# Gated cross-attention block with routed experts: row gathers six ahead, gate logits from uncentred rows, second expert bias added by VectorE

### What is the reference?

```python
x = x + tanh(g_xattn) * attention(layernorm(x), ctx, ctx, mask)     # 2048 rows of 256, 16 heads, 64 keys
# feed-forward, on z = layernorm(x), no gain and no bias
logits = z @ w_gate + b_gate                                         # 8 experts
route_p, route_idx = max(softmax(logits)), argmax(softmax(logits))
h = relu(z @ W1[e] + b1[e])                                          # 256 -> 1024
y = h @ W2[e] + b2[e]                                                # 1024 -> 256, only e = route_idx counts
x = x + tanh(g_ffn) * y * route_p
```

### What does the change do?

The rows gathered ahead go from four to six. The gathers start after the first index table instead of both. The gate logits come from x1 as it is, and the mean times the column sums of the gate matrix is subtracted afterwards; TensorE makes the sums once, in step 3. TensorE turns tokens before heads in each step except one. The second bias leaves the matmul chain of the expert stage: SyncE reads the slot's expert into a register, loads that expert's bias row to all partitions, three buffers in turn, and VectorE adds it in a pass of its own. ScalarE no longer makes `select`.

```diff
-AHEAD = 4
+AHEAD = 6
+BIASES = 3
@@ sync
+            experts = [sp.alloc_register(f"bias_of_{n}") for n in range(2)]
+            sp.wait_ge(slots_ready, SLOT_TABLES)
+            sp.wait_ge(w2_lo_made, TILES)
+            for a in range(SLOTS):
+                sp.reg_load(experts[a % 2], slot_ei[0:1, a:a + 1])
+                e = sp.snap(experts[a % 2], min_val=0, max_val=E - 1)
+                wait_past(sp, y_ready, a - BIASES + 1)
+                sp.dma_start(bias_rows[:, a % BIASES, :], b2[bass.ds(e, 1), :].rearrange("e d -> (e d)").partition_broadcast(P)
+                             ).then_inc(bias_loaded[a % BIASES], 16)
@@ gpsimd
-            pool.wait_ge(idx_ready, 2)
+            pool.wait_ge(idx_ready, 1)
             ...
             for g in range(AHEAD):
                 gather_gate(g)
+            pool.wait_ge(idx_ready, 2)
@@ scalar, step3
-                if slot(a + 2):
-                    nc.scalar.activation(select[:, a + 2, :], c16_sb[0:BROWS, H_ONE:H_ONE + P], ACT.Copy,
-                                         scale=slot_is[:, bass.ds(a + 2, 1)])
@@ vector, step
+                    if tile(i - 2):
+                        dve.wait_ge(turned_x, i + 3)
                     nc.vector.scalar_tensor_tensor(
                         x1_now[:, :], ps_out[:, 0:D], tanh_g[:, 0:1], x_sb[:, i - 1, :],
                         ALU.mult, ALU.add).then_inc(x1_made, 1)
...
-                    if tile(i - 2):
-                        dve.wait_ge(turned_x, i + 3)
-                    dve.wait_ge(x1_aggr, i)
-                    nc.vector.tensor_scalar(xc[:, :], x1_now[:, :], x1_mv[:, i - 1, 0:1],
-                                            None, ALU.subtract).then_inc(xc_ready, 1)
...
+                    if i == 3:
+                        dve.wait_ge(sums_made, 1)
+                        nc.vector.tensor_copy(wg_sums[:, :], ps_sums).then_inc(sums_ready, 1)
@@ vector, routing
+            link(route, nc.vector.tensor_tensor(r_a[:, :, :], by_tile(x1_mv[:, :, 0]), by_expert(wg_sums[:, :]),
+                                                ALU.mult))
             dve.wait_ge(std2_ready, 1)
             link(route, nc.vector.tensor_tensor(r_b[:, :, :], by_tile(r_t[:, :]), by_expert(bg_sb[:, :]), ALU.mult))
+            link(route, nc.vector.tensor_tensor(r_b[:, :, :], r_b[:, :, :], r_a[:, :, :], ALU.subtract))
@@ vector, step3
-                    nc.vector.scalar_tensor_tensor(y_rows[odd], ps_y[odd][:, 0:D], gate_p[:, bass.ds(a, 1)],
+                    dve.wait_ge(bias_loaded[a % BIASES], (a // BIASES + 1) * 16)
+                    wait_past(dve, y_ready, a)
+                    nc.vector.scalar_tensor_tensor(y_sum[:, :], bias_rows[:, a % BIASES, :], WSC * WSC,
+                                                   ps_y[odd][:, 0:D], ALU.mult, ALU.add).then_inc(y_summed, 1)
+                    dve.wait_ge(y_summed, a + 1)
+                    nc.vector.scalar_tensor_tensor(y_rows[odd], y_sum[:, :], gate_p[:, bass.ds(a, 1)],
                                                    residual[:, a, :], ALU.mult, ALU.add
                                                    ).then_inc(y_ready, 1)
@@ tensor, step
+                if i == TILES:
+                    turn_heads()
+                    turn_tokens()
+                else:
+                    turn_tokens()
+                    turn_heads()
@@ tensor, before step 3
+                    pe.wait_ge(attn_made, i)
+                    for c in range(DC):
+                        mm = pe.matmul(ps_sums, ones, wg_sb[:, c, :], start=(c == 0), stop=(c == DC - 1))
+                    mm.then_inc(sums_made, 1)
@@ tensor, step3
-                    pe.matmul(y, select[:, a, :], b12_rows[:, F:F + D], start=True, stop=False)
```

More of the change, by code:

```diff
@@ L58 @@
 SHIFT = 4
+SLOT_TABLES = 2
+BIASES = 3
 LOW = (TILES - 1) | NONE
@@ L85, in flamingo_block @@
 def flamingo_block(nc, x, ctx, mask_col, gates, wq, wk, wv, wo, bias_cols, b_o,
-                   w_gate, b_gate, w1, w2, b12, c32, c16, out):
+                   w_gate, b_gate, w1, w2, b12, b2, c32, c16, out):
     x1_dram = nc.dram_tensor("x1_rows", (N, D), F32, kind="Internal").ap()
@@ L152, in flamingo_block @@
         k_t = rows[:, 0:2 * D].rearrange("p (c b k) -> p c b k", c=DC, b=B)
+        bias_rows = w_raw(CHUNKS - 1, 1, 1)[:, 0:BIASES * D].rearrange("p (n d) -> p n d", d=D)
         y_rows = [rows[:, (n + 2) * D:(n + 3) * D] for n in range(2)]
@@ L164, in flamingo_block @@
         xn = sb("xn", [P, D])
-        xc = sb("xc", [P, D])
+        wg_sums = sb("wg_sums", [P, E])
         xt_pair = sb("xt_pair", [P, 2, DC, P])
@@ L196, in flamingo_block @@
         slot_e = sb("slot_e", [P, SLOTS])
-        slot_is = sb("slot_is", [BROWS, SLOTS])
+        y_sum = sb("y_sum", [P, D])
         slot_ei = sb("slot_ei", [P, SLOTS], I32)
@@ L217, in flamingo_block @@
         b12_rows = sb("b12_rows", [BROWS, F + D], BF16)
-        select = stage[0:BROWS, SLOTS * D:].bitcast(BF16)[:, 0:SLOTS * P].rearrange(
-            "p (a t) -> p a t", t=P)
         slot_16 = sb("slot_16", [BROWS, SLOTS], BF16)
@@ L243, in flamingo_block @@
         ps_logits = ps_pv[:, LOGIT:LOGIT + TILES * E].rearrange("p (t e) -> p t e", e=E)
+        ps_sums = ps_pv[:, LOGIT + TILES * E:LOGIT + (TILES + 1) * E]
         ps_rank = ps_q[:, 0:(TILES + 1) * E].rearrange("p (t e) -> p t e", e=E)
@@ L323, in flamingo_block @@
         x1_aggr = sem("x1_aggr")
-        xc_ready = sem("xc_ready")
+        sums_made = sem("sums_made")
+        sums_ready = sem("sums_ready")
         x1_stored = sem("x1_stored")
@@ L358, in flamingo_block @@
         y_ready = sem("y_ready")
+        y_summed = sem("y_summed")
+        bias_loaded = [sem(f"bias_loaded{n}") for n in range(BIASES)]
         scattered = [sem(f"scattered{n}") for n in range(2)]
@@ L471, in _ @@
             sp.wait_ge(prob_stored, 16)
+            experts = [sp.alloc_register(f"bias_of_{n}") for n in range(2)]
[7 more added lines that the diff above has]
+                             ).then_inc(bias_loaded[a % BIASES], 16)
+            for n in range(BIASES):
+                sp.wait_ge(bias_loaded[n], 16 * ((SLOTS + BIASES - 1 - n) // BIASES))
         @block.gpsimd
@@ L562, in _ @@
             pool.wait_ge(x1_made, TILES)
-            pool.indirect_dma_start(residual[:, AHEAD, :], None, x1_dram,
+            pool.indirect_dma_start(residual[:, SLOTS - 1, :], None, x1_dram,
                                     bass.IndirectOffsetOnAxis(ap=idx_in[:, 0:1], axis=0)
@@ L703, in step @@
                     keys_to_sbuf()
-                if i == 1:
+                if i == 2:
                     deviations(3, slice(FIRST, TILES))
@@ L725, in _ @@
             load_sqrt()
-            act.wait_ge(slots_ready, 3)
+            act.wait_ge(slots_ready, SLOT_TABLES)
             def step3(a, odd):
-                if slot(a + 2):
-                    nc.scalar.activation(select[:, a + 2, :], c16_sb[0:BROWS, H_ONE:H_ONE + P], ACT.Copy,
-                                         scale=slot_is[:, bass.ds(a + 2, 1)])
                 if slot(a + 1):
@@ L931, in before @@
                 if i == TILES + 1:
+                    dve.wait_ge(x1_aggr, TILES)
                     nc.vector.tensor_scalar(r_t[:, :], x1_mv[:, :, 1], EPS, None, ALU.add
@@ L1030, in _ @@
             link(route, nc.vector.tensor_scalar(slot_e[:, :], slot_e[:, :], float(E - 1), None, ALU.min))
-            nc.vector.tensor_scalar(slot_is[:, :], slot_e[0:BROWS, :], c32_sb[0:BROWS, C_ECOL:C_ECOL + 1],
-                                    WSC, ALU.is_equal, ALU.mult).then_inc(slots_ready, 1)
             nc.vector.tensor_scalar(slot_16[:, :], slot_e[0:BROWS, :], c32_sb[0:BROWS, C_ECOL:C_ECOL + 1],
@@ L1169, in step, with turn_heads, turn_tokens @@
                     make_keys(1)
[L1170 to L1177, removed]
-                        for c in range(DC):
[L1179 to L1185, removed]
+                def turn_heads():
+                    if tile(i - 1):
+                        pe.wait_ge(attn_made, i)
+                        for c in range(DC):
+                            mm = pe.transpose(ps_q[:, c * P:(c + 1) * P], attn[:, c * P:(c + 1) * P], ident)
+                        mm.then_inc(turned_o, 1)
+                def turn_tokens():
+                    if 2 <= i + 2 < TILES or tile(i - 2):
+                        if tile(i + 2):
+                            pe.wait_ge(xn_ready, i + 3)
+                            for c in range(DC):
+                                mm = pe.transpose(ps_x[:, c * P:(c + 1) * P], xn[:, c * P:(c + 1) * P], ident)
+                        if tile(i - 2):
+                            pe.wait_ge(x1_made, i - 1)
+                            for c in range(DC):
+                                mm = pe.transpose(ps_x[:, D + c * P:D + (c + 1) * P], x1_now[:, c * P:(c + 1) * P],
+                                                  ident)
+                        mm.then_inc(turned_x, 1)
```

(7 more changed lines are left out.)

### Where does the old version spend its time?

How to read it: one execution, slowest core, us unless ns; L and a number is a source line. 1 busy time by engine, 2 the same in 40 slices (tenths; PEclk the granted TensorE clock), 3 DMA queues, 4 the chain that set the end, 5 groups by cost and what they waited for, 6 DMA issues and landing times.

```text
span 289.7 us, 7943 instructions
## 1 busy us (share of the span) xinstructions
PE 268.9 (93%) x2788; PEld 238.8 (82%) x2788; DVE 224.4 (77%) x509; ACT 173.0 (60%) x431; POOL 171.5 (59%) x194
## 2 busy tenths in 40 slices
PE   6899889999999999989668999999998999999995
PEld 3688769998889899976336999999997999989994
DVE  4797957899999999987766877777757876768762
ACT  2387796787877778875405554554554545644550
POOL 4039287888987998898147354455436645464212
PEclk9999999999999999999979999999999999999999
DMA  5966672445546555101111011111101111112000
GB/s 172 349 188 219 202 247 93 154 163 171 171 160 211 188 167 188 68 18 38 18 38 40 20 60 41 34 49 56 39 15 56 49 54 31 41 43 50 23 14 2
DMA packets 20981, 28.54 MB, mean 99 GB/s; under 512 B 3613, under 2 KB 17567, under 8 KB 20944
## 3 DMA queue, kind: packets, MB, share of 16 engines
q1 hardware_dynamic: 17648, 22.51, 23.6%
q0 software_dynamic: 3024, 5.26, 6.4%
q10 hardware_dynamic: 272, 0.26, 0.3%
HBM read 23.82 MB, written 5.12 MB: 100 GB/s over the span
## 4 chain that ended last, share of the span: by engine, by line
PE 58%; DVE 18%; issue 12%; DMA 6%; POOL 3%; ACT 2%; POOLq 1%; SPq 0%; DVEq 0%; ACTq 0%
PE ps L1354 6%; PE ps L1243 6%; PE ps L1357 6%; PE ps L1355 6%; PE ps L1379 5%; PE ps L1381 5%; PE ps L1380 5%; DMA stage<-x_rows,idx_in 5%; PE ps L1165 4%; PE ps L1220 3%; DVE row_max L869 3%; PE ps L1212 3%; PE ps L1194 2%; DVE weights_even L861 2%; DVE weights_odd L861 2%
## 5 line engine op out<-in xcount | busy, mean ns | idle before, releaser
L744 ACT ACTIVATE w_qo<-ps,stage 128x128 f32<-128x128 f32 x184 | 52.5, 372 | 14.2 <-PE ps L1357 14.1
L593 POOL DMA_INDIRECT out<-weights_even,idx_out x23 | 23.4, 1018 | 51.5 <-DVE weights_even L1102 50.8
L1354 PE MATMUL ps<-xt_pair,weights_even 128*128 128x128 f16 x184 | 40.3, 219 | 2.8 <-DVE xt_pair L1084 2.7
L1355 PE MATMUL ps<-xt_pair,weights_even 128*128 128x128 f16 x184 | 40.3, 219 | 0.0
L1354 PE MATMUL ps<-xt_pair,weights_odd 128*128 128x128 f16 x184 | 40.3, 219 | 0.0
L1355 PE MATMUL ps<-xt_pair,weights_odd 128*128 128x128 f16 x184 | 40.3, 219 | 0.0
L1357 PE MATMUL ps<-xt_pair,weights_even 128*128 128x128 f16 x184 | 40.3, 219 | 0.0
L1357 PE MATMUL ps<-xt_pair,weights_odd 128*128 128x128 f16 x184 | 40.3, 219 | 0.0
L572 POOL DMA_INDIRECT stage<-x_rows,idx_in x23 | 22.3, 971 | 22.5 <-issue 22.5
L1049 DVE CAST work_a<-w_qo 128x512 f16<-128x512 f32 x46 | 20.6, 447 | 19.4 <-DVE stats L1057 10.4
L1051 DVE TENSOR_TENSOR work_c<-w_qo,work_a 128x512 f16<-128x512 f32 x46 | 32.5, 705 | 1.6
(11 more groups left out here) (185 smaller groups left out, 802.0 us busy)
## 6 DMA issues: line engine op xcount, KB each, us to landing
weights_odd<-w SPq DMA_DIRECT2D x16, 512.0 KB, 4.0
weights_even<-w SPq DMA_DIRECT2D x16, 512.0 KB, 4.2
x_rows<-x_now SPq DMA_DIRECT2D x16, 128.0 KB, 1.8
stage<-x SPq DMA_DIRECT2D x3, 512.0 KB, 7.5
stage<-x SPq DMA_DIRECT2D x2, 256.0 KB, 5.1
stage<-x_rows,idx_in POOLq DMA_INDIRECT x24, 2.8
gate_p<-gate_rows,idx_in POOLq DMA_INDIRECT x23, 2.7
out<-weights_even,idx_out POOLq DMA_INDIRECT x23, 2.5
```

The lines of the kernel that those rows point to most:

```text
L593: pool.indirect_dma_start(out, bass.IndirectOffsetOnAxis(ap=idx_out[:, a:a + 1], axis=0), y_rows[a % 2], None, bounds_check=last_row, oob_ ...
L744: ins = nc.scalar.activation(h_full[:, cols], ps_h[1 - odd][:, cols], ACT.Relu, bias=b1_slots[:, f, bass.ds(a + 1, 1)])
L1354: pe.matmul(o, w_hi, x_hi[:, c, :], start=(c == 0), stop=False)
L1355: pe.matmul(o, w_hi, x_lo[:, c, :], start=False, stop=False)
```

### What were the times without the change?

| what | value |
|---|---|
| median of 3 runs | 291.62 us (291.44 to 291.89) |
| the profiled execution: its own time, its span | 291.52 us, 289.7 us |
| TensorE matmul busy | 268.9 us (93%) |
| VectorE busy | 224.4 us (77%) |
| ScalarE busy | 173.0 us (60%) |
| GpSimd busy | 171.5 us (59%) |
| mean granted TensorE clock | 0.992 |
| the chain that ended last, by engine | PE 58%, DVE 18%, issue 12%, DMA 6%, POOL 3% |
| VectorE in 156 to 289 us, at its slot statistics for gathered rows | waited 5.9 us, 3 times |

### What was predicted before the run?

Bound: TensorE and VectorE together until about 135 us, TensorE from 156 us. Terms 2.5 + 1 + 0.5 + 2.5 + 3.2 - 0.5 = 9.2 us off 291.6 gave 282.4 us, 8 times in 10 between 279.0 and 287.0.

### Faster or slower?

The edit saved 3.0% of the run time.

The changed kernel takes 283.8 us (median of 4 runs, 282.66 to 284.27). The kernel before, run beside it, took 291.75 us (median of 4). The ratio is 0.970 with a 95% interval of 0.964 to 0.977: faster by 2.3 to 3.6%. The profiled execution took 283.58 us, its span is 281.4 us (before 289.7 us).

The account below looks back on a forecast made before the run.

Parts of the forecast that it names:

- Attention tiles: Stage one: without VectorE's centring pass, and with tokens turned during the wait for heads, 0.25 us in some ten steps, 2.5 us saved.
- The early wait for heads in step 3: Stage one, step 3: an early wait for heads may take back part of the 2.5 us; no size given.
- Routing: Routing: VectorE sat 1.03 us behind the centring before the logits came; 1 us counted as saved.
- the two small passes: Routing: two small VectorE passes are added, mostly ahead of the logits' arrival; no size of their own.
- Earlier gathers: Routing: the gathers no longer wait for the second index table, 0.5 us saved.
- Bias matmul: Expert slots: the bias matmul holds TensorE 0.11 us a slot, times 23 slots, 2.5 us saved.
- The added VectorE pass: Expert slots: it fits idle time in every slot except the last, where it adds 0.5 us.
- Late gathers: First expert layer: gathers six ahead should end TensorE's waits of 2.3 and 1.5 us; 3.2 us counted.
- The rival, that VectorE or the bias transfers pace the slots: Expert slots: 23 passes of 0.5 us lie in the path, 11.5 us against 9.2, about 294 us; chance of slower 0.07.

### Why was the prediction right in sum, and where it was not?

The forecast was 282.4 us, faster by 9.2 us; measured were 283.8 us against 291.75 us, 8.0 us, and 8.3 us between the spans. What made the kernel faster is that TensorE waits less and has one matmul a slot less, in two places of about the same size: 4.1 us in the 16 attention tiles and 4.3 us in the 23 expert slots. That the sum came so near is in part luck: 1.6 us came from a line that the prediction didn't speak of, and the terms for the routing, the earlier gathers and the late gathers were 2.5 us too large together.

- **Attention tiles: forecast 2.5 us, measured 4.1 us; a term was missing.** The reason given was that VectorE's centring pass delays the heads for which TensorE waits, and that turning tokens first fills the wait. TensorE's waits for the heads went from 9.1 us in 14 to 1.5 us in 3. With the pass put back alone the tiles took 1.6 us longer; 1.2 us is left by difference for the order of turning, which was not put back alone. The step that was missing is a change that the cut diff leaves out: ScalarE's third root, with two table loads of 1.28 us, moved from step 1 to step 2. With it put back alone the tiles took 1.6 us longer in the trace (the kernel 1.1 us by the medians, within their noise), as TensorE waited 1.89 us, and 0.30 us in the changed kernel, for heads that ScalarE could not copy between the loads. That kernel's tiles are 2.5 us shorter than in the kernel before, the size forecast for the pass and the order. The early wait for heads in step 3 was to take back part of that. The two steps in which the column sums are made and copied are 0.65 us longer than before; TensorE's weight load for the sums began 0.2 us behind the heads, after 0.38 us idle, and what makes up the rest isn't shown.
- **Routing: forecast 1 us, measured 0.5 us; the step that the two small passes lie ahead of the logits' arrival failed.** The wait for the logits (1.03 us) went, but the product with the column sums came in its place on the path (0.76 us) together with a subtraction (0.29 us), and the logits were then added without a wait.
- **Earlier gathers: forecast 0.5 us, measured -0.2 us; this step failed.** The first gather was issued 0.9 us after the index table instead of 1.5 us, and the rows were normalised at 147.22 us. But TensorE was in twelve warm-up matmuls on constants until 148.18 us, at a granted clock of 0.50 (they took 4.00 us; 3.69 us before, at 0.57). What was saved in front was waited for behind.
- **Bias matmul: forecast 2.5 us, measured 2.5 us.** A slot went from 5.64 to 5.53 us, times 23. With the matmul put back alone the slot was 5.64 us again and the kernel took 285.6 us. The added VectorE pass was hidden, and at the end it cost 0.4 us where 0.5 us was forecast.
- **Late gathers: forecast 3.2 us, measured 1.9 us; the term was mis-sized.** The waits of TensorE's weight loads (2.3 us) and of its matmuls (1.5 us) were put together (3.8 us, of which 3.2 us were counted), but the two are records of mostly the same pauses. The long slots of the kernel before were 1.36 and 0.56 us too long, and after the change none is.
- **The rival, that VectorE or the bias transfers pace the slots (about 294 us), was wrong with the gathers six ahead but has a core.** With only the distance put back to four the kernel took 291.0 us, with the bias as a matmul as well 287.9 us. The bias rows are a gain of about 2 us only with the longer distance; with the shorter one they are a loss of 2 to 3 us. The prediction added the two terms as if each stood by itself.

Main cause, then: with the attention stage's three changes (pass, order, table loads) put back the kernel took 288.7 us, 4.9 us of the 8; with bias and distance put back 287.9 us, 4.1 us. The two sum to 9.0 us by medians and 9.4 us by spans, where the gain is 8.0 and 8.3 us; 0.9 us of the spans' excess is that x1 of the first tile came 0.4 and 0.5 us later in these two kernels, ahead of anything changed. So no third part of any size is left.

### What carries over to other kernels?

A term for idle time is read from the length of the period on the bounding engine, once: here the turnings of rows gave 1.9 us, while adding the waits of weight loads and matmuls counted the pauses twice. Two changes that use the same slack, here a longer distance for the gathers and an added pass and load per slot, are to be tried in a square, as either may have another sign without the other. Read every hunk of a diff against the waits of its stage: a table load moved by one step was worth as much as the pass that was taken out.

### What did the runs show of the hardware?

A pause of TensorE costs more than its length when the granted clock falls behind it: with the gathers four ahead and the bias rows, after 3.38 us idle the clock was 0.61 over the next 4.2 us, 1.6 us on top; in the 5 us around a pause of 1.95 us in the same kernel it stayed at 1.00. A scatter of GpSimd behind which it drains its queue, and the next gather, start 4.0 to 6.0 us apart: 5.40 and 3.95 us in the kernel before, 6.03 and 4.78 us in the changed one, 5.36 and 4.68 us with four ahead, 4.83 and 4.77 us with four ahead and no bias rows. In none of them did it issue anything else. Without a drain it is 1.33 us (218.14 to 219.47 us in the kernel before).
